# Expert rows added onto preset rows by serial scatters, residual kept on chip, one stream read at the end

**Trace summary.** How to read it: one execution, slowest core, us unless ns; L and a number is a source line. 1 busy time by engine, 2 the same in 40 slices (tenths; PEclk the granted TensorE clock), 3 DMA queues, 4 the chain that set the end, 5 groups by cost and what they waited for, 6 DMA issues and landing times. The chain is left out here.

```text
span 2844.3 us, 39231 instructions
## 1 busy us (share of the span) xinstructions
PE 949.1 (33%) x6721; PEld 859.0 (30%) x6722; DVE 1113.0 (39%) x3854; ACT 686.1 (24%) x2602; POOL 1800.4 (63%) x1908
## 2 busy tenths in 40 slices
PE   5311111122121111221111111221266299999800
PEld 5211111111111111111111111211255288888700
DVE  6533333333333333333333333333366322222287
ACT  4122222222222222222222222222154022222121
POOL 3677777777777777777777777777537322222267
PEclk9555555555555555555555555555555599999955
DMA  5222222222222222222222222222235876766564
GB/s 170 54 58 57 57 57 57 57 57 57 57 57 57 57 57 57 57 57 57 57 57 57 57 57 57 57 57 57 40 134 176 261 227 212 227 226 212 172 210 154
DMA packets 210414, 281.94 MB, mean 99 GB/s; under 512 B 64456, under 2 KB 151923, under 8 KB 210016
## 3 DMA queue, kind: packets, MB, share of 16 engines
q0 software_dynamic: 59872, 135.00, 19.4%
q1 hardware_dynamic: 135296, 132.81, 15.2%
q10 hardware_dynamic: 14976, 11.83, 1.4%
HBM read 228.88 MB, written 45.06 MB: 96 GB/s over the span
## 5 line engine op out<-in xcount | busy, mean ns | idle before, releaser
L188 POOL DMA_INDIRECT rows<-node_table,index x1568 | 1480.4, 944 | 536.1 <-issue 470.3
L601 PE MATMUL p_win<-hot_ex,msg 128*65 128x64 f32 x3136 | 393.8, 319 | 1556.6 <-DVE hot_ex L713 1278.3
L601 PEld LDWEIGHTS p_win<-hot_ex,msg 128*65 128x65 f32 x3136 | 359.6, 229 | 1590.7 <-issue 1295.8
L636 ACT ACTIVATE p_part<-rows,attr_all 128x64 f32<-128x64 f32 x1568 | 388.3, 299 | 1428.5 <-DMA rows<-node_table,index 1428.5
L682 DVE TENSOR_TENSOR part<-rows,p_attr 128x544 f32<-128x544 f32 x196 | 141.4, 721 | 867.9 <-DMA rows<-node_table,index 548.8
L1310 POOL DMA_INDIRECT expert_rows<-ys,back x104 | 101.0, 971 | 355.3 <-DVE back L1451 284.1
L675 DVE TENSOR_TENSOR shared<-shared,p_win 65x64 f32 x784 | 171.0, 218 | 393.6 <-issue 312.9
L1399 PE MATMUL p_h<-xt,w_ring 128*128 128x128 f32 x1664 | 205.6, 277 | 5.6 <-issue 5.5
L1399 PEld LDWEIGHTS p_h<-xt,w_ring 128*128 128x128 f32 x1664 | 201.3, 193 | 18.8 <-issue 14.9
L1409 PE MATMUL p_y<-shared,hid_t 128*128 x832 | 199.4, 382 | 20.1 <-DVE hid_t L1438 17.6
L1409 PEld LDWEIGHTS p_y<-shared,hid_t 128*128 128x128 f32 x832 | 149.8, 190 | 42.4 <-issue 26.3
(11 more groups left out here) (223 smaller groups left out, 1102.2 us busy)
## 6 DMA issues: line engine op xcount, KB each, us to landing
w_ring<-in_w SPq DMA_DIRECT2D x104, 512.0 KB, 5.5
rows<-node_table,index POOLq DMA_INDIRECT x1568
xs<-dispatched SPq DMA_DIRECT2D x104, 129.0 KB, 5.3
b_t<-in_b SPq DMA_DIRECT2D x104, 128.0 KB, 4.4
shared<-expert_rows SPq DMA_DIRECT2D x12, 896.0 KB, 11.0
shared<-in_w ACTq DMA_DIRECT2D x16, 512.0 KB, 11.6
token_rows<-in_x SPq DMA_DIRECT2D x7, 896.0 KB, 5.4
residual<-x SPq DMA_DIRECT2D x7, 896.0 KB, 6.1
```

The lines of the kernel that those rows point to most:

```text
L188: pool.indirect_dma_start(out=rows[:, s, k, :], out_offset=None, in_=table, in_offset=bass.IndirectOffsetOnAxis(ap=index[:, s, k:k + 1], a ...
L601: last = pe.matmul(psum[0:MSG, u * HEADS * W:(u + 1) * HEADS * W], msg[:, v, k, :], weighted[:, k, :, :].rearrange("p h w -> p (h w)"), st ...
L636: last = act.activation(p_part[:, v, k, :], rows[:, s, k, COLS:COLS + HD], ACT.Copy, scale=attr_all[:, 1, ds(c * K + k, 1)])
```

**Starting point.**

| | us |
|---|---|
| median of 3 runs | 2847.72 (2847.03 to 2848.01) |
| the profiled execution's own time | 2846.09 |
| its span | 2844.3 |
| GpSimd busy | 1800.4 (63%) |
| VectorE busy | 1113.0 (39%) |
| TensorE matmul busy | 949.1 (33%) |
| ScalarE busy | 686.1 (24%) |
| first to last expert scatter | 2272.7 to 2693.9 |
| first load of the last stage | 2705.07 |

**Reference program.**

```python
x = x + gnn(layernorm(x), edge_index, edge_attr)        # x1, the residual
h = layernorm(x)                                        # what the experts see
topk_vals, topk_idx = top_k(h @ gate_w + gate_b, 2)
topk_w = softmax(topk_vals)
expert_out = relu(h @ w1[e] + b1[e]) @ w2[e] + b2[e]
moe = sum(topk_w * expert_out[topk_idx])
y = h + moe
out = x + (y - mean(y)) / sqrt(var(y) + 1e-5) * gamma + beta
```

**Change tried.**

- A routed row carries one more number, the difference of its two best logits. The expert stage works out the row's weight from it, and scales the result and the bias by that weight before the scatter.
- The node stage writes the normalised rows to `expert_rows`, which has one stream now. The scatters add onto these rows, and each waits until the one before it has landed.
- x1 overwrites the node's rows in `token_rows` and stays there. `residual` is gone. GpSimd adds `beta` to it between the scatters.
- The last stage loads one stream, takes its statistics, normalises into PSUM, multiplies by `gamma` on VectorE and adds x1 on GpSimd.

```diff
-    expert_rows = nc.dram_tensor("expert_rows", (2 * NP, D), F32).ap()
-    residual = nc.dram_tensor("residual", (NP, D), F32).ap()
+    expert_rows = nc.dram_tensor("expert_rows", (NP + P, D), F32).ap()
...
# node stage, stores
-                    sp.wait_ge(s_x1, (i + 1) * U)
-                    sp.dma_start(rv[i] if isinstance(i, int) else
-                                 rv[ds(i, 1)].rearrange("g p u d -> (g p) u d"), x1[:, v, :, :])\
-                      .then_inc(s_out[v], 16)
                     sp.wait_ge(s_nm, (i + 1) * U)
-                    sp.dma_start(token_rows[:, ds(i * U, U), :], xn[:, v, :, 0:D]).then_inc(s_kept[v], 16)
+                    sp.dma_start(kv[i] if isinstance(i, int) else
+                                 kv[ds(i, 1)].rearrange("g p u d -> (g p) u d"), xn[:, v, :, 0:D]).then_inc(s_kept[v], 16)
...
# expert stage, GpSimd
                     pool.wait_ge(s_ys, j + 1)
+                    after(pool, s_gone[(r - 1) % R5], 16 * i + (16 if r else 0))
                     settle(pool, turns)
                     pool.indirect_dma_start(
                         out=expert_rows, out_offset=bass.IndirectOffsetOnAxis(ap=back[:, r, :], axis=0),
-                        in_=ys[:, r, :], in_offset=None, bounds_check=2 * NP - 1, oob_is_err=False)\
+                        in_=ys[:, r, :], in_offset=None, compute_op=ALU.add)\
                         .then_inc(s_gone[r], 16)
...
+                def with_beta(t):
+                    pool.tensor_tensor(tile_row(token_rows, t), tile_row(token_rows, t), beta[:, :], ALU.add)\
+                        .then_inc(s_xb, 1)
...
+                pool.wait_ge(s_beta, 16)
+                for t in range(NT % (LEAST - 4)):
+                    with_beta(t)
+                with pool.Fori(1, LEAST - 3) as i:
+                    for r in range(R5):
+                        step(i * R5 + r, r, i, False)
+                        if r % 2:
+                            with_beta(i * 2 + (NT % (LEAST - 4)) - 2 + r // 2)
...
# expert stage, ScalarE
+                    act.activation(odds[:, r:r + 1], xs[:, r, D + 2:D + 3], ACT.Exp).then_inc(s_odds, 1)
...
+                    act.wait_ge(s_weight, 4 * j + 4)
+                    act.wait_ge(s_b2[r], 16 * (i + 1))
+                    after(act, s_ys, j - 1)
+                    act.activation(b2_w[:, r % 2, :], b2_t[:, r, :], ACT.Copy, scale=weight[:, r:r + 1])\
+                       .then_inc(s_bw, 1)
...
# expert stage, VectorE
+                    dve.tensor_copy(back[:, r, :], xs[:, r, D:D + 1]).then_inc(s_bi, 1)
+                    dve.wait_ge(s_odds, j + 1)
+                    dve.tensor_scalar(first_w[:, r:r + 1], odds[:, r:r + 1], 1.0, None, ALU.add).then_inc(s_weight, 1)
...
+                    dve.reciprocal(first_w[:, r:r + 1], first_w[:, r:r + 1]).then_inc(s_weight, 1)
...
                     dve.wait_ge(s_y, j + 1)
-                    dve.wait_ge(s_b2[r], 16 * (i + 1))
-                    dve.tensor_tensor(ys[:, r, :], p_y[:, r % 2, 0:D], b2_t[:, r, :], ALU.add).then_inc(s_ys, 1)
+                    dve.wait_ge(s_bw, j + 1)
+                    dve.scalar_tensor_tensor(out=ys[:, r, :], in0=p_y[:, r % 2, 0:D], scalar=weight[:, r:r + 1],
+                                             in1=b2_w[:, r % 2, :], op0=ALU.mult, op1=ALU.add).then_inc(s_ys, 1)
...
# last stage, ScalarE
-                        act.activation(norm[:, v, u, :], mix[:, v, u, :], ACT.Identity, bias=nmr[:, u:u + 1],
+                        after(act, s_gm, i * U + u - reuse(u, RN, U) + 1)
+                        act.activation(p_norm[:, u % RN, 0:D], y0[:, v, u, :], ACT.Identity, bias=nmr[:, u:u + 1],
                                        scale=rstd[:, u:u + 1]).then_inc(s_nm, 1)
...
# last stage, VectorE: both mixing passes are gone
-                        dve.scalar_tensor_tensor(out=mix[:, v, u, :], in0=y0[:, v, u, :], scalar=weight(t, 0),
-                                                 in1=tile_row(token_rows, t), op0=ALU.mult, op1=ALU.add)\
-                           .then_inc(s_m0, 1)
...
-                        dve.scalar_tensor_tensor(out=mix[:, v, u, :], in0=y1[:, v, u, :], scalar=weight(t, 1),
-                                                 in1=mix[:, v, u, :], op0=ALU.mult, op1=ALU.add).then_inc(s_m1, 1)
...
-                        last = dve.bn_stats(stats[:, u, :], mix[:, v, u, :])
+                        last = dve.bn_stats(stats[:, u, :], y0[:, v, u, :])
...
+                    after(dve, s_out[v], 16 * k)
+                    for u in range(U):
+                        dve.wait_ge(s_nm, i * U + u + 1)
+                        dve.tensor_tensor(out_rows[:, v, u, :], p_norm[:, u % RN, 0:D], gamma[:, :], ALU.mult)\
+                           .then_inc(s_gm, 1)
```

More of the change, by code:

```diff
@@ L66 @@
 LEAST = -(-2 * N // P // R5)
-assert LEAST >= 3
+assert LEAST >= 6 and NT == 2 * (LEAST - 4) + NT % (LEAST - 4)
 NJ = (2 * N + E * (P - 1)) // P + 1
@@ L71 @@
 SLOTS = E * CAP + P
-XROW = D + 2
+XROW = D + 3
 STEPS = 5
-CONSTANTS = 13
+CONSTANTS = 15
 FAR = 1.0e6
@@ L766, in stage_nodes @@
 def stage_nodes(nc, tensors, g):
-    token_rows, top_w, expert_f, expert_of_tile, row_of_tile, more_turns, run_end, pad_row, residual, dispatched = (
-        g[n] for n in ("token_rows", "top_w", "expert_f", "expert_of_tile", "row_of_tile", "more_turns", "run_end",
-                       "pad_row", "residual", "dispatched"))
+    token_rows, expert_f, expert_of_tile, row_of_tile, more_turns, run_end, pad_row, dispatched = (
+        g[n] for n in ("token_rows", "expert_f", "expert_of_tile", "row_of_tile", "more_turns", "run_end",
+                       "pad_row", "dispatched"))
+    expert_rows = g["expert_rows"]
     ident, ones, eps, acc, run_max, neg_shift, sent = (
@@ L814, in stage_nodes @@
         slot_i = sb("slot_i", [P, 2, G], I32)
-        spare = x1[:, :, :, :].rearrange("p v u d -> p (v u d)")
+        spare = sb("spare", [P, E * NT + (2 + E) * NJ])
         many = spare[:, 0:E * NT].rearrange("p (e t) -> p e t", e=E)
@@ L866, in stage_nodes @@
         s_pad = sem("padding_written")
-        s_gap = sem("logit_gap")
-        s_exp = sem("second_exp")
+        s_kept = [sem("rows_kept0"), sem("rows_kept1")]
         turns = sem("dve_turns3")
@@ L882, in _ @@
                 sp.dma_start(gate_b[:, :], g["gate_b"].partition_broadcast(P)).then_inc(s_in, 16)
-                rv = residual.rearrange("(g u p) d -> g p u d", p=P, u=U)
+                kv = expert_rows[0:NP, :].rearrange("(g u p) d -> g p u d", p=P, u=U)
                 def step(i, v, k):
-                    sp.wait_ge(s_x1, (i + 1) * U)
-                    sp.dma_start(rv[i] if isinstance(i, int) else
-                                 rv[ds(i, 1)].rearrange("g p u d -> (g p) u d"), x1[:, v, :, :])\
-                      .then_inc(s_out[v], 16)
                     sp.wait_ge(s_nm, (i + 1) * U)
-                    sp.dma_start(token_rows[:, ds(i * U, U), :], xn[:, v, :, 0:D]).then_inc(s_kept[v], 16)
+                    sp.dma_start(kv[i] if isinstance(i, int) else
+                                 kv[ds(i, 1)].rearrange("g p u d -> (g p) u d"), xn[:, v, :, 0:D]).then_inc(s_kept[v], 16)
                 alternate(sp, step)
-                for v in range(2):
-                    sp.wait_ge(s_out[v], 16 * ((NG + 1 - v) // 2))
                 sp.wait_ge(s_run, 1)
@@ L903, in _ @@
                 sp.dma_start(dispatched[E * CAP:SLOTS, :], pad_row[:, :]).then_inc(s_pad, 16)
+                sp.wait_ge(s_pad, 16 * (E + 1))
                 for v in range(2):
                     sp.wait_ge(s_kept[v], 16 * ((NG + 1 - v) // 2))
-                sp.wait_ge(s_pad, 16 * (E + 1))
             @block.gpsimd
@@ L915, in _ @@
                 pool.memset(pad_row[:, 0:D], 0.0).then_inc(s_c, 1)
-                pool.memset(pad_row[:, D:XROW], FAR).then_inc(s_c, 1)
+                pool.iota(pad_row[:, D:D + 1], pattern=[[1, 1]], base=NP, channel_multiplier=1,
+                          allow_small_or_imprecise_dtypes=True).then_inc(s_c, 1)
+                pool.memset(pad_row[:, D + 1:D + 2], FAR).then_inc(s_c, 1)
+                pool.memset(pad_row[:, D + 2:XROW], 0.0).then_inc(s_c, 1)
                 pool.memset(ones_b[:, :], 1.0).then_inc(s_c, 1)
@@ L970, in step @@
                     act.wait_ge(s_rc, 2 * i + 2)
+                    after(act, sent[v], 16 * G * k)
                     after(act, s_kept[v], 16 * k)
-                    after(act, sent[v], 16 * G * k)
                     for u in range(U):
-                        act.activation(xn[:, v, u, 0:D], x1[:, v, u, :], ACT.Identity,
+                        act.activation(xn[:, v, u, 0:D], tile_row(token_rows, i * U + u), ACT.Identity,
                                        bias=nmr[:, u:u + 1], scale=rstd[:, u:u + 1]).then_inc(s_nm, 1)
@@ L1097, in attention @@
                                .then_inc(s_attn, 1)
-                    after(dve, s_nm, (i - 1) * U)
-                    after(dve, s_out[v], 16 * k)
```

(160 more changed lines are left out.)

13 lines of the change are left out of this document (removed).

**Predicted.** The prediction took TensorE to bound the expert stage up to the last scatter, and VectorE the last stage. From 2847.7 us it took off 58 and added 27 for the scatters: 2817 us, range 2775 to 2935 us.

**Outcome.** The edit cost 2.3% of the run time.

The changed kernel takes 2913.63 us (median of 8 runs, 2909.82 to 2915.7) against 2847.32 us for the kernel before (8 runs): the ratio is 1.0233, with a 95% interval of 1.0222 to 1.0244. It is slower by 66 us, where 31 us faster was forecast. The profiled execution has a span of 2917.4 us, 73.1 us more than before.

A forecast was written before the change was run, and what follows sets the result against it.

The forecast's parts named there:

- The expert stage is bound by TensorE: Expert stage: TensorE busy 394.6 of 423 us; a tile takes the larger of 4.09 us and the scatter's whole round.
- I take 4.35 us per tile: Expert stage: waiting scatters, landing between 2.1 and 4.8 us, slow the tile from 4.09 us, adding 0.26 x 103 = 27 us.
- the best case: Expert stage: a scatter lands 2.1 us after its issue at the least; at that the round hides.
- Slower tiles were expected to thin out the loads: Expert stage: given as the reason for a tile time in between, taken as 4.35 us.
- The new weight operations fit into idle time: Expert stage: the new weight operations fit into idle time of VectorE and ScalarE; no time added.
- The last stage saves 58 us: Last stage: two mixing passes (12.3 us) go, ScalarE's 3.55 us pass joins the chain; seven groups save 7 x 8.3 us.
- the 9.7 us forecast: Last stage, one group: 18.0 - 12.3 + 3.55 = 9.2 us, and about 0.5 us of handshakes.
- The strongest way to the other side: Expert stage: adding scatter lands about 1 us later, tile 5.8 us, adds 176 us, ends at 2966 us; slower given 0.35.

**Why the prediction was wrong.**

The main cause of the slowdown is the chain of adding scatters that wait for one another. It takes 5.45 us per tile, where a tile took 4.09 us before at TensorE's pace; that adds 140 us over 103 tiles. With the wait taken away (second choices in a stream of their own and padding rows dropped, so that no row is shared) the changed kernel took 2787.8 us in place of 2913.6.

- "The expert stage is bound by TensorE, and the tile takes the larger of its work and the scatter's round." Right: the stage now runs at the pace of the scatters, and TensorE's share of it fell from 93% to 76%.
- "I take 4.35 us per tile, which adds 27 us." This is the step that failed. Three parts of the round were too small:
  - The landing was set equal to the round. Another 0.8 us pass from a landing to the next start: with no loads left a scatter lands in 3.8 us, and the next starts 4.6 us after it.
  - The adding was given no latency, for want of a row with its price. Undisturbed, an adding scatter lands after 3.7 us at the least, a plain one of as many rows after 2.3 to 2.4 us; with the adding alone taken away from the changed kernel the tile fell from 5.45 to 4.56 us and the time to 2826.0 us. These two parts already put the floor at 4.6 us, above the 4.09 us to be beaten. The 2.1 us taken for the best case belonged to the last scatter of all, which moved no row: its rows were all padding, and the kernel before drops those.
  - Slower tiles were expected to thin out the loads. They did, from 216 to 164 GB/s, but the loads still delayed the scatters: without most of the first-layer weight loads the tile took 4.80 us and the kernel 2848.1 us.
- "The new weight operations fit into idle time." Right: with all of them in place, and neither adding nor waiting, the tile takes 4.11 us.
- "The last stage saves 58 us." The mechanism was right: both mixing passes go, and ScalarE's normalising pass joins the chain. The gain was larger, 69 us from the last scatter's issue to the end, since a group takes 8.2 us and not the 9.7 us forecast: the product with `gamma` starts 0.6 us behind ScalarE's pass and runs beside it.
- "The strongest way to the other side: the adding scatter lands about 1 us later than the plain median of 4.8 us, so 5.8 us per tile and 2966 us." The side was right, and the forecast put 0.35 on it. The size came near in part by luck. Adding scatters that wait land earlier than that plain median, after 4.3 us; the rival also left out the 0.8 us of the restart, and the two errors partly cancel.

By terms, the forecast missed 113 us in the scatters (1.10 us x 103) and was 11 us too modest for the last stage. Together that is 102 us, where the medians give 2913.6 - 2817 = 97 us; the terms are read from a profiled execution that took 5.6 us more than the median.

The wait cannot simply be left out of the change as it stands, because both choices of a node add onto one row. On this the Trainium skill, "DMA: Bandwidth & Descriptors", section "Rules for kernel authors", says that an accumulating DMA reads its destination and writes it later with nothing holding the bytes in between, so that the next one on the same bytes must wait for its semaphore. No run here put two adding scatters on one row at once.

The two costs compound rather than add: the adding alone cost 10 us and the waiting alone 48 us, together 136 us. Without the wait, a scatter's latency is hidden behind three others. With the wait and plain scatters, an undisturbed round takes 3.2 us, and 53 of 103 rounds take less than 4.0 us; they partly make up for the long ones, and the mean is 4.56 us. With the wait and adding, an undisturbed round takes 4.6 us. All 103 rounds are longer than the 4.09 us that they should hide behind, and nothing is made up.

**What to carry to other kernels.**

When transfers that ran several deep are made to wait for one another, their latency becomes a pace: add up the time from issue to landing and the restart, with the price of the new operation, and compare it with the work per tile before counting any gain elsewhere. Here 69 us saved in the last stage could not pay for 1.36 us on each of 103 tiles. In-place accumulation that forced such a chain lost here. The last stage's gain (one stream, residual kept on chip) should be sought in a way that leaves the scatters independent. No run here did that in full: the kernels without the wait leave out the second choice, which the last stage would also have to read, so their times are not those of a finished kernel. And look at what a row's smallest value belongs to before using it as a floor: here it was a transfer that moved nothing.

**What the runs showed of the hardware.**

An adding scatter of 128 rows of 1 KB is dearer than a plain one in three places. GpSimd's issue takes 1.55 us in place of 0.97. The landing without loads takes 3.7 to 3.9 us, where plain ones of 128 rows landed after 2.3 to 2.4 us (before) or 2.4 us (one at a time). And the software queue, which carries the scatters, handles more packets. Its lines for single scatters at the end of the expert stage (packets, MB, share of 16 engines): the last but one of the kernel before, the last of the kernel before, which moved no row, and the last of the changed kernel:

```profile
q0 software_dynamic: 48, 0.13, 11.2%
```

```profile
q0 software_dynamic: 48, 0.00, 1.0%
```

```profile
q0 software_dynamic: 144, 0.13, 18.7%
```

The empty scatter landed after 2.1 us, so the rows themselves add only 0.2 to 0.3 us to the landing of a plain one. An adding scatter has three times the packets of a plain one, 144 against 48. The same queue over the whole run, on the page of the kernel before, then on that of the changed kernel:

```profile
q0 software_dynamic: 59872, 135.00, 19.4%
```

```profile
q0 software_dynamic: 69856, 135.88, 22.0%
```

The bytes differ by less than 1%, most of it padding rows that are now written. The packets differ by 9,984, which is 96 for each of the 104 scatters. The same line with adding and no wait has 69856 packets, and with neither 59872, so this comes with the adding. Also not expected: without the wait, adding scatters landed after 6.8 us in the median, plain ones after 4.5 us, and yet the kernel lost only 10 us by it.
